# Order of small work in the graph layer of a one-core GNN and mixture-of-experts kernel

**Profiler page.** The page is one execution under the profiler, slowest core; times in us unless marked ns, Lnnn a source line. Parts: engine busy times, 40 slices in busy tenths (PEclk is TensorE's granted clock), DMA queues, the critical chain, the costliest instruction groups (busy, mean ns, idle before and its releaser), DMA issues.

```text
span 705.9 us, 8591 instructions
## 1 busy us (share of the span) xinstructions
PE 445.9 (63%) x3888; PEld 164.6 (23%) x3888; DVE 94.0 (13%) x233; ACT 55.5 (8%) x136; POOL 6.2 (1%) x10
## 2 busy tenths in 40 slices
PE   4999885992566554555456656565455556665566
PEld 2556554230112111121112111121112111211111
DVE  8715605200000000000000000000000000000000
ACT  3123322000000000000000000000000000000001
POOL 2000000000000000000000000000000000000000
PEclk9999996997777877877777777787787777778798
DMA  8999999999999999999999999999999999999997
GB/s 337 425 427 422 426 426 414 370 469 416 428 453 421 423 442 442 420 431 457 416 435 442 428 420 435 453 420 435 446 423 435 438 435 420 435 449 420 425 412 279
DMA packets 10845, 299.06 MB, mean 424 GB/s; under 512 B 1587, under 2 KB 1779, under 8 KB 2244
## 3 DMA queue, kind: packets, MB, share of 16 engines
q1 hardware_dynamic: 10272, 298.49, 98.6%
q10 hardware_dynamic: 518, 0.19, 0.1%
q0 software_dynamic: 32, 0.04, 0.0%
HBM read 298.32 MB, written 0.39 MB: 423 GB/s over the span
## 4 chain that ended last, share of the span: by engine, by line
DMA 58%; PE 38%; DVE 1%; ACT 1%; issue 1%; ACTq 0%; DVEq 0%
DMA ring<-in_w 54%; PE bank L1029 18%; PE bank L809 11%; DMA ring<-in_w_end 4%; PE bank L1015 2%; PE bank L991 2%; DMA etw<-in_etw 1%; PE bank L954 1%; PE bank L928 1%; PE bank L821 1%; PE bank L917 0%; PE bank L838 0%; PE bank L886 0%; PE bank L812 0%; PE bank L905 0%
## 5 line engine op out<-in xcount | busy, mean ns | idle before, releaser
L991 PE MATMUL bank<-ring,xT 128*32 128x512 f32 x1024 | 141.1, 713 | 102.9 <-DMA ring<-in_w 102.5
L1029 PE MATMUL bank<-ring,qk 128*32 128x512 f32 x960 | 134.6, 711 | 106.2 <-DMA ring<-in_w 105.4
L991 PEld LDWEIGHTS bank<-ring,xT 128*32 128x32 f32 x1024 | 34.7, 129 | 207.7 <-DMA ring<-in_w 114.5
L1029 PEld LDWEIGHTS bank<-ring,qk 128*32 128x32 f32 x960 | 34.5, 128 | 193.8 <-issue 192.7
L809 PE MATMUL bank<-ring,qk 128*32 128x256 f32 x576 | 44.0, 390 | 3.0 <-ACT qk L414 2.3
L812 PE MATMUL bank<-ring,qk 128*32 128x256 f32 x192 | 44.0, 390 | 0.0
L1015 PE MATMUL bank<-x_s,sc 128*96 128x512 f32 x62 | 35.0, 647 | 12.2 <-DVE x_s L776 11.4
L765 DVE COPY qk<-bank 128x512 f32<-128x512 f32 x14 | 9.7, 691 | 233.3 <-PE bank L1003 233.3
L776 DVE COPY x_s<-bank 128x512 f32<-128x512 f32 x14 | 9.7, 691 | 225.1 <-PE bank L1029 225.1
L456 ACT ACTIVATE qk<-bank 128x512 f32<-128x512 f32 x16 | 9.6, 597 | 332.7 <-PE bank L991 332.7
L809 PE MATMUL bank<-ring,xT 128*32 128x256 f32 x432 | 34.1, 396 | 0.0
(11 more groups left out here) (188 smaller groups left out, 185.5 us busy)
## 6 DMA issues: line engine op xcount, KB each, us to landing
ring<-in_w SPq DMA_DIRECT2D x16, 2048.0 KB, 20.0
ring<-in_gnn_w SPq DMA_DIRECT2D x12, 2048.0 KB, 29.8
ring<-in_w SPq DMA_DIRECT2D x2, 4096.0 KB, 27.1
ring<-in_gnn_w SPq DMA_DIRECT2D x4, 1024.0 KB, 10.5
ring<-in_w SPq DMA_DIRECT2D x4, 1024.0 KB, 21.4
ring<-in_w_end SPq DMA_DIRECT2D x3, 1024.0 KB, 27.0
ring<-in_w_end SPq DMA_DIRECT2D x2, 512.0 KB, 27.2
ring<-in_w SPq DMA_DIRECT2D x26, 28.9
```

The costliest lines, as they stand in the source:

```text
L991: last = mm(ps_h[SLOTS * j:SLOTS * (j + 1), :], xg[:, k, :], w[:, HALF * j:HALF * (j + 1)], start=(k == 0), stop=(k == W1C - 1))
L1029: last = mm(ps_y[d][SLOTS * j:SLOTS * (j + 1), :], h_T[:, P * c + SLOTS * j:P * c + SLOTS * (j + 1)], w[:, j, :], start=(c == 0), stop=(c ...
```

**Old kernel.**

| What | Value |
|---|---|
| Median time (3 runs) | 707.67 us (707.07 to 708.85) |
| Profiled execution: its own time, its span | 707.7 us, 705.9 us |
| TensorE busy in matmuls | 445.9 us (63%) |
| VectorE, ScalarE busy | 94.0 us, 55.5 us |
| Main DMA queue's share of 16 engines | 98.6% |
| Moved, mean rate | 299.06 MB, 424 GB/s |
| First expert matmul | at 121.34 us |

**Computes.**

```python
def _L0_gnn_ref(x, edge_index, edge_type, ...):        # x is layer-normed first
    q, k, v = x @ wq.T + bq, x @ wk.T + bk, x @ wv.T + bv
    q2, k2, v2 = q @ wiq.T + biq, k @ wik.T + bik, v @ wiv.T + biv      # then split in heads
    mask = _build_mask(...)      # 96x96 from 3168 edges; the last edge of a cell sets it
    attn = softmax(q2 @ k2.T / 8 + mask)
    return (attn @ v2) @ wo.T + bo                      # seven 1024x1024 matrices in all
def _L0_ffn_ref(x, gate_w, w1, w2):                     # x is layer-normed first
    combine = ...                # softmax of the two best of 8 gate logits, per node
    for e in range(8):
        out = out + combine[..., e, None] * (relu(x @ w1[e].T) @ w2[e].T)   # hidden 4096
    return out
x = x + gnn(x); x = x + ffn(x)
```

**Change tried.** The first four `cells` matmuls move from ahead of the Q projection to its middle. VectorE builds both one-hot arrays before the first comparison. The scores of banks 0 and 1 stay ahead of the V transposes, those of banks 2 and 3 go behind them. Of the V columns, VectorE writes the first four blocks with one operation, and ScalarE the rest. Of the copies of the second V, ScalarE keeps two and VectorE takes the three of the tail; of the four copies of transposed probabilities each engine takes two. The transfers and the number of matmuls are the same.

```diff
             transposes(xn, (6, 7), N, xT_done, xn_ready)
+            pe.wait_ge(xT_ready, 2)
+            project(Q, xT, early)
             pe.wait_ge(rows_ready, 1)
             pe.wait_ge(const_ready, 1)
-            pe.wait_ge(xT_ready, 2)
             cells(range(4))
-            project(Q, xT, range(GC))
+            project(Q, xT, late)
             cells(range(4, NG))
...
+            scores(range(2))
             to_columns(V)
+            scores(range(2, 4))
             pe.wait_ge(natT_read, 5)
             project(V2, qvT, range(GC))
...
             pe.wait_ge(v2_ready, 1)
+            pe.wait_ge(v2_tail, 1)
...
-                    pe.wait_ge(probsT_ready, b + 1)
+                    pe.wait_ge(probsT_ready[half], par + 1)
--- VectorE
-            for g in range(4):
-                compare(g)
             for one_hot, end in ((dst1h, 1), (src1h, 0)):
                 step(tt(one_hot, iota16[:, None, :].to_broadcast([N, EC, N]), ...))
-            for g in range(4, NG):
+            for g in range(NG):
                 compare(g)
...
+            dve.wait_ge(natT_done, V + 1)
+            tt(qvT[:, 0:4, :], quarter(bank[2 * (V % 2)]), colb[:, V, 0:4, None].to_broadcast([P, 4, N]),
+               ALU.add).then_inc(vT_ready, 1)
             for b in range(4):          # scale, mask, maximum of the scores
...
+            dve.wait_ge(gnn_used, GC * V2 + GC)
+            for g in range(TOKENS):
+                last = nc.vector.tensor_copy(v2[T32 * g:T32 * (g + 1), WIDE:D], bank[2 + g // 2][...])
+            last.then_inc(v2_tail, 1)
+            for b in range(2, 4):
+                dve.wait_ge(probsT_done, b + 1)
+                nc.vector.tensor_copy(probsT[:, 4 * b:4 * b + 4, :], quarter(bank[4 + b], N)).then_inc(
+                    probsT_ready[1], 1)
--- ScalarE
-                for k in range(TURNS):
+                for k in range(4 if i == V else 0, TURNS):
...                                       # the 2-group columns go last, behind a wait on vT_ready for V
-            nc.scalar.copy(v2[:, HALF:WIDE], bank[3][0:N, 0:WIDE - HALF])
-            for g in range(TOKENS):
-                last = nc.scalar.copy(v2[T32 * g:T32 * (g + 1), WIDE:D], ...)
-            last.then_inc(v2_ready, 1)
-            for b in range(4):
+            nc.scalar.copy(v2[:, HALF:WIDE], bank[3][0:N, 0:WIDE - HALF]).then_inc(v2_ready, 1)
+            for b in range(2):
                 act.wait_ge(probsT_done, b + 1)
```

More of the change, by code:

```diff
@@ L242, in gnn_moe_kernel @@
         score_done, score_sub, score_exp = sem("score_done"), sem("score_sub"), sem("score_exp")
-        probs_ready, probsT_done, probsT_ready = sem("probs_ready"), sem("probsT_done"), sem("probsT_ready")
-        v2_ready = sem("v2_ready")
+        probs_ready, probsT_done = sem("probs_ready"), sem("probsT_done")
+        probsT_ready = [sem("probsT_ready0"), sem("probsT_ready1")]
+        vT_ready = sem("vT_ready")
+        v2_ready, v2_tail = sem("v2_ready"), sem("v2_tail")
         pv_done, oT_ready = sem("pv_done"), sem("oT_ready")
@@ L410, in to_columns @@
                     c = P * (k - TURNS)
[L411 to L415, removed]
+                    nc.scalar.activation(out[:, k, 2 * T32:N], b[:, c + N:c + P], ACT.Identity,
+                                         bias=colb[:, i, k:k + 1])
+                if i == V:
+                    act.wait_ge(vT_ready, 1)
+                for k in range(TURNS, KT):
+                    c = P * (k - TURNS)
+                    last = nc.scalar.activation(out[:, k, 0:2 * T32].rearrange("p (g r) -> p g r", r=T32),
+                                                a[:, :].rearrange("p (g c) -> p g c", g=2)[:, :, c + N:c + P],
+                                                ACT.Identity, bias=colb[:, i, k:k + 1])
                 last.then_inc(natT_read, 1)
@@ L428, in _ @@
             nc.scalar.copy(v2[:, 0:HALF], bank[2][0:N, :])
-            nc.scalar.copy(v2[:, HALF:WIDE], bank[3][0:N, 0:WIDE - HALF])
-            for g in range(TOKENS):
-                last = nc.scalar.copy(v2[T32 * g:T32 * (g + 1), WIDE:D],
-                                      bank[2 + g // 2][N:P, 256 * (g % 2):256 * (g % 2) + 256])
-            last.then_inc(v2_ready, 1)
-            for b in range(4):
+            nc.scalar.copy(v2[:, HALF:WIDE], bank[3][0:N, 0:WIDE - HALF]).then_inc(v2_ready, 1)
+            for b in range(2):
                 act.wait_ge(probsT_done, b + 1)
-                nc.scalar.copy(probsT[:, 4 * b:4 * b + 4, :], quarter(bank[4 + b], N)).then_inc(probsT_ready, 1)
+                nc.scalar.copy(probsT[:, 4 * b:4 * b + 4, :], quarter(bank[4 + b], N)).then_inc(probsT_ready[0], 1)
             nc.scalar.activation(warm[:, :], warm[:, :], ACT.Sqrt).then_inc(act_step, 1)
@@ L635, in _ @@
             step(nc.vector.memset(rt[:, 9, 0:1], 0.0))
+            dve.wait_ge(gnn_used, GC * V2 + GC)
+            for g in range(TOKENS):
+                last = nc.vector.tensor_copy(v2[T32 * g:T32 * (g + 1), WIDE:D],
+                                             bank[2 + g // 2][N:P, 256 * (g % 2):256 * (g % 2) + 256])
+            last.then_inc(v2_tail, 1)
[3 more added lines that the diff above has]
+                    probsT_ready[1], 1)
             for b in range(2):
@@ L881, in _, with scores @@
             pe.wait_ge(map_read, NG)
[L882 to L888, removed]
+            def scores(banks):
+                for b in banks:
+                    for c in range(4):
+                        h = 8 * (b // 2) + 2 * c + b % 2
+                        r = slice(HD * (h % 2), HD * (h % 2) + HD)
+                        last = mm(bank[4 + b][0:N, P * c:P * c + N], q2T[r, h // 2, :], k2T[r, h // 2, :],
+                                  start=True, stop=True)
+                    last.then_inc(score_done, 1)
+            scores(range(2))
             to_columns(V)
+            scores(range(2, 4))
             pe.wait_ge(natT_read, 5)
```

**Predicted.** The prediction took the weight stream, not TensorE, to bound the kernel. Closing the hole gave 707.67 - 2.8 = 704.9 us; it predicted 705.0 us, with a range of 704.2 to 706.4 us.

**Outcome.** The edit hardly moved the run time (-0.22%).

The changed kernel takes 705.95 us (median of 18 runs, 705.75 to 706.49) against 707.14 us (18 runs, 706.64 to 709.62). The ratio is 0.9978 with a 95% interval of 0.9971 to 0.9985: 0.22% faster by the ratio, and 1.2 us (0.17%) by the medians.

The account below looks back on a forecast made before the run.

Parts of the forecast that it names:

- one hole at 120 to 130 us: Weight stream: two slices fall to 298 and 315 GB/s, as 20 slots are full and TensorE has not freed one.
- The forecast of 4 to 7 us: Graph stage, TensorE's path to the first expert: the experts begin 4 to 7 us earlier, which exceeds the hole.
- its first term: Start of the graph stage: the change takes away TensorE's wait for the edge rows, 1.6 us.
- The V columns: Graph stage: most of TensorE's 2.3 us wait for the V columns goes, about 1.8 us.
- the forecast 1.0 us for the copies: Graph stage: most of the 1.2 us wait behind the copies of the second V goes, about 1.0 us.
- 1.5 us for the clock: Behind the V wait: if that wait becomes short, the clock of 0.72 may stay at 1.00, 1.5 us more.
- 2.8 us of mean rate: Hole's missing bytes at 427 GB/s: it closes, and the stream ends no more than about 2.8 us sooner.
- The strongest way to the other side: Later cells or probabilities: VectorE holds TensorE up for what is saved elsewhere; the hole stays, 707.6 us.

**Why the direction was right and the size was not.**

- **What bounds the kernel.** The prediction said that the weight stream sets the time and TensorE matters only through one hole at 120 to 130 us. That held. The changed kernel began its experts 5.73 us earlier (115.61 against 121.34 us), the hole vanished (86.40 MB against 85.32 MB from 60 to 260 us), and most of the 5.73 us brought nothing.
- **How much earlier the experts begin.** The forecast of 4 to 7 us held, but its first term did not. The start was to bring 1.6 us. TensorE did begin the Q projection 2.8 us earlier, but then worked 5.4 us at half clock (up to 15.3 us; three matmuls in 0.42 us, later in 0.21 us) where it had worked 4.0 us so, and the cells came back at 0.94 us in its middle: 1.0 us was left at the later cells. The V columns brought 1.8 us more by the start of the second V projection, as forecast. From there to the product with the probabilities another 2.5 us came, the sum of the forecast 1.0 us for the copies and 1.5 us for the clock: the clock had been 0.50 for 3.4 us behind the 2.3 us pause and no longer fell, and the wait behind the copies went from 1.2 to 0.4 us.
- **What the hole is worth: the step that failed.** The prediction took the bytes that the hole lacked, 2.8 us of mean rate, for 2.8 us of time at the end. The measured gain was 1.2 us by the medians. The main cause is that a transfer is made of 16 parts that run apart, and the mean counts all of them while the end waits for the last. Just ahead of the hole the first and the last of the 16 landing marks of a transfer lay 3.9 us apart. The Trainium skill, page "DMA: Bandwidth & Descriptors", section "Why a DMA increments its semaphore by 16 and not by 1", says that a DMA runs on up to 16 DMA engines that finish independently, and that the count of 16 alone tells that all has landed. By that, the 16 marks are the engines, and the trace agrees with it, with marks of one transfer up to 6.2 us apart.
- **Where the rest of the hole went.** The hole let the late parts catch up: in it the first mark came 4.4 us late and the last 1.0 us, and the marks then lay 0.5 us apart. A packet of the instruction queue, at 134.84 us on one part, set the last mark back by another 1.4 us in the next transfer, so that near 155 us the last part was 2.4 us behind that of the changed kernel. Up to there the mean, 2.5 us between the two traces, was nearly right. But the changed kernel, without a hole, kept its parts 4.1 us apart, and near 563 us such a packet pushed its last part back by 1.3 us. In the kernel before, whose parts lay 1.9 us apart, the packet of the same turn came at 402.6 us and did not move the last mark. Near 641 us the leading part of the changed kernel was 4.3 us ahead, its last part only 1.1 us, and the time fell by 1.2 us. The changed kernel thus took back about half of what the closed hole had brought. There is one trace for each kernel, so it is not shown that the step near 563 us comes in every run; the 18 runs within 0.7 us (705.75 to 706.49 us) speak for it.
- **What showed it.** With only the cells and one-hots moved, experts began 3.2 us earlier and the kernel took 705.97 us, the whole gain of the full change; the last mark near 641 us was that of the changed kernel within 0.1 us, though the first came 1.2 us later. With the experts of the changed kernel held back by VectorE until 122.73 us it took 708.18 us, and held back until 126.29 us 711.63 us. There the mean hole was 8.3 us, the last part near 641 us was 5.9 us behind, and the time was 5.7 us over the changed kernel. With 26 extra matmuls ahead of the gating logits the mean hole was 2.3 us and the median only 0.3 us over the changed kernel, but its profiled execution took 707.69 us, as its last part fell back by 1.5 us near 672 us. In all eight traces the span ends 4.5 us behind the last mark of the last weights, or 5.2 us in the two where TensorE still had a clock of 0.50 from 696 to 698 us. With 11 and with 16 extra matmuls the mean hole was 0.3 us both times, the last marks were 1.5 us apart and the spans too.
- **The chances and the number.** They put 0.70 on faster by over 0.3%. That rested wholly on the 2.8 us; with the 1.2 us that came it is within 0.3%, where it ended at 0.22%. The forecast of 705.0 us lies 0.95 us from the measured 705.95 us, although the gain was missed by 1.5 us. The rest is luck: the kernel before took 707.67 us in the three runs that the sum started from, and 707.14 us in 18.
- **The span of the profile.** The profiled spans differ by 1.9 us, 0.7 us more than the medians. In the profiled execution of the kernel before, TensorE worked through the last chunks at half clock (0.50 from 694 to 698 us) and ended 5.2 us behind the last large landing (705.9 - 700.7); after, it ended 4.5 us behind it (704.0 - 699.5).

The strongest way to the other side, that VectorE would hold TensorE up at the later cells or at the probabilities, did not happen: the waits of the changed kernel have none for VectorE at the later cells, from 78 to 84 us TensorE was busy for all 6.00 us, and at the product it waited 0.4 us for VectorE.

**What to carry to other kernels.**

A hole in the mean rate of a stream is worth only what it costs the part that lands last, and it also brings the parts together again. So compare the last landing marks of the same transfers in both kernels, behind the hole and again near the end, before its bytes are turned into time; the marks just round the hole are not enough (1.0 us there, 2.4 us one transfer later, 1.1 us near the end). Where a stream bounds the kernel, the engine that frees its buffers must be early enough to keep that last part fed, and anything beyond brings nothing: here the move of the cells and one-hots had the whole gain alone. A delay made for an experiment must be read back from its trace, as the five delays here started the experts more than a microsecond off what was meant, up to 4.3 us, mostly because matmuls ran at another clock than assumed.

**What the runs showed of the hardware.**

The 16 parts drift apart in steps. In the changed kernel the spread of a transfer's marks rose from 2.6 to 3.9 us near 82 us and from 4.1 to 5.3 us near 563 us. In the kernel with only the front moved it rose by 1.3 us near 82 us and by 1.1 us near 486 us, with 11 extra matmuls by 1.2 us near 254 us, with 26 by 1.5 us near 672 us. Each step is the first landing or the second behind a packet of 16,384 bytes on the instruction queue (80.1 and 554.2, 80.0 and 476.7, 239.5, 664.9 us), which took 1.0 to 1.1 us:

```profile
q8 instruction: 19, 0.31, 0.2%
```

That is 0.2% of the engines' time. The packet records show what one such packet does. On one part a packet starts within 0.01 us of the end of the one before, so the parts can be followed. In the changed kernel one part, whose 64 KB packets took 2.42 us each, had the instruction packet at 554.154 us (1.085 us) and then a packet of 2.90 us, so it was 1.55 us later than without it. It had been 0.3 us ahead of the last part, and the last mark slipped by 1.3 us. With 26 extra matmuls the packet at 664.9 us fell on the last part itself, and the last mark slipped by 1.5 us. In the kernel before, the part with the instruction packet at 134.84 us gave its mark 1.4 us late, which is what the last mark slipped behind the hole. So each of these packets cost its own part about 1.5 us, and the last mark moves only as far as that part comes out behind all others. No run took the packets away, and only these three were followed part by part. The Trainium skill, page "Runtime: NRT & Kernel Launch", section "Instruction fetch mechanics", says that instructions are refilled in blocks of 16 KiB over a DMA queue and calls the cost of crossing a block mostly hidden. The sizes agree, and here the packets are not hidden from a stream that fills all 16 parts: the three that were followed cost their part about 1.5 us each. A hole puts the parts together again: behind it the marks of the kernel before lay 0.5 us apart.
